# Three input transfers, their queues and waits, and four identity copies at the start of a cross-attention and mixture-of-experts kernel

## The chip, the cores and the metric

One Trainium2 chip, all 8 NeuronCores; each core computes one of the 8 batch elements and the cores exchange nothing. The metric is the device time in microseconds (us) of the slowest core. Engines are called PE (TensorE), ACT (ScalarE), DVE (VectorE), POOL (GpSimd) and SP (SyncE).

## What is computed

Per batch element x is 256 tokens x 128 features and the context ctx has the same shape. The reference, cut to what matters:

```python
x = x + xattn(layernorm(x), ctx, ctx, mask)      # 16 heads of width 8
x = x + ffn(layernorm(x))

# xattn: q = ln @ w_q.T + b_q, k = ctx @ w_k.T + b_k, v = ctx @ w_v.T + b_v
scores = einsum('bhtd,bhsd->bhts', qh, kh) / sqrt(8) + mask
out = softmax(scores) @ vh;  return out @ w_o.T + b_o

# ffn: sigmoid router over 16 experts (2 of 4 groups, then the top 4),
#      routed experts silu(x @ gate.T) * (x @ up.T) @ down.T, plus one shared expert
```

Everything is float32. The changed part prepares the first matmuls: the layer norm of x, the projections of keys and queries, and the constant matrices with which their rows are laid out.

## The kernel before

Each engine's program is written out by hand and runs in its own order; semaphores join the engines. The 256 tokens are two tiles of 128 (TT = 2). The work of a core goes through these stages:

- Loads. SP issues all input transfers one after the other on its one queue (lines 269 to 274): `x` (128 KB, into `x_in`), `front` (257 KB: b_q, b_k, ctx, w_k, w_q, into `front_sb`), `middle` (528 KB: mask, w_v, b_v, b_o, w_o, router, into `mid_sb`), `w_gate_up` in two parts (384 and 768 KB) and `w_down` (576 KB). It waits for nothing before the results are to be stored.
- Constants. POOL writes zeros, the 128x128 identity `ident` (lines 283 and 285), and the zero halves of four layout tiles `lay_k_high`, `lay_k_low`, `lay_q_high`, `lay_q_low` (line 290), then `v_ext` (lines 291 and 294). DVE's `lay_rows` (line 844) copies pieces of `ident` into the other halves of the four layout tiles: four copies of 128x256 at line 848, the first things that DVE does behind three small memsets. ACT loads its exponential table and runs one idle exponential (line 661).
- Layer norm of x. DVE's `norm_x` (line 824): statistics (822, 831), variance plus epsilon (833), the scaled query bias `bq_scaled`, which waits for `front` (835), and the centred x (838). POOL raises the variance to the power -0.5 (298), DVE multiplies (842). The result is `xn`.
- Projections. PE first runs matmuls on zeros to be busy (`keep_busy`, line 357; WARM_UP = 8 of 512 columns and BRIDGE = 4 of 256 columns, lines 568 and 569). Then, in this fixed order: `project_k` (365, waits for `front`), one more zero matmul, `turn_xn` for both tiles (401, waits for `xn`), one zero matmul, `project_q` (407, waits for ACT's copies of the turned `xn` and for `wq_scaled`, ACT line 748), `lay_keys(0)` (377 and 378, waits for the layout tiles), `lay_queries(0)` (391 and 394), `project_v` (414, waits for `middle`), and `scores(0)` (430, waits for `q_pack`, DVE line 868, and `k_pack`, ACT line 684).
- Attention. From `scores(0)` on, DVE takes the masked row maxima (887), POOL, ACT and DVE share the subtraction of the maxima, PE turns the scores (446), ACT takes exponentials (707), PE multiplies with the values (461). Four rounds of four units for each pair of head groups follow each other without a break.
- Output projection, second layer norm, router and experts follow to the end.

ACT's order at the start is: idle exponential, `wq_scaled` (748), `k_high` (670), the copies of the turned `xn` (680), `q_high` (676, needs `bq_scaled`), `k_pack` (684). DVE's is: layout copies, `norm_x`, `k_low` (856), `q_low` (862), `q_pack` (868), maxima. POOL needs `middle` for `x_bias` (315), which stands ahead of its first subtraction (304).

Of the kernel before, what the change touches and what calls it, by code (L numbers as in the profile page):

```python
# [17 lines left out]
H, HD = 16, 8  # L18
E, I = 16, 64
P = 128  # L20
# [13 lines left out]
COPIES = ROWS // HD  # L34

Q_HIGH, Q_LOW = slice(0, 2), slice(2, 4)
K_HIGH, K_LOW = slice(0, COPIES, 2), slice(1, COPIES, 2)
# [14 lines left out]
PARTS = 1 + E * I // ROUTED_PART  # L52
STAGES = TT * PARTS

WARM_UP, BRIDGE = 8, 4

WEIGHT_STEPS, ROUTE_STEPS = 10, 13

# [67 lines left out]
def build(nc, x, front, middle, w_gate_up, w_down, out):  # L126
    f32, f32r, bf16 = mybir.dt.float32, mybir.dt.float32r, mybir.dt.bfloat16
    ALU, ACT = mybir.AluOpType, mybir.ActivationFunctionType
    scale = float(1.0 / np.sqrt(np.float32(HD)))

    es = ExitStack()
    with es:
        def sb(name, shape, dt=f32):
            return es.enter_context(nc.sbuf_tensor(name, shape, dt))

        def sem(name):
            return es.enter_context(nc.semaphore(name))
# [6 lines left out]
        front_sb = sb("front_sb", [P, FRONT_N])  # L144
        mid_sb = sb("mid_sb", [P, MIDDLE_N])
        gate_up_t, down_t = sb("gate_up_t", [P, 2 * HIDDEN]), sb("down_t", [P, NC, D])
        b_q, b_k = front_sb[:, FRONT["b_q"]], front_sb[:, FRONT["b_k"]]
# [7 lines left out]
        ident = sb("ident", [P, P])  # L155
# [3 lines left out]
        wq_scaled, bq_scaled = sb("wq_scaled", [P, D]), sb("bq_scaled", [P, 1])  # L159
# [4 lines left out]
        q_high, q_low, k_high, k_low = (sb(name, [P, S], f32r) for name in ("q_high", "q_low", "k_high", "k_low"))  # L164
# [53 lines left out]
        x_loaded, front_loaded, mid_loaded = sem("x_loaded"), sem("front_loaded"), sem("mid_loaded")  # L218
        gate_up_loaded, down_loaded = sems("gate_up_loaded", 2), sem("down_loaded")
        zeros_ready, idle_ready, idle_done, pads_ready = sem("zeros_ready"), sem("idle_ready"), sem("idle_done"), sem("pads_ready")  # L220
        pool_const, ident_ready, v_zeroed = sem("pool_const"), sem("ident_ready"), sem("v_zeroed")
        lay_zeroed, lay_ready, bq_ready, be_ready, wq_ready = sem("lay_zeroed"), sem("lay_ready"), sem("bq_ready"), sem("be_ready"), sem("wq_ready")
# [24 lines left out]
        def copies_of(part):  # L247
            return lay[part][:].rearrange("p g (r c d) -> p (g r) c d", r=PER_QUAD, c=COPIES)
# [18 lines left out]
        @block.sync  # L267
        def _(sp):
            sp.dma_start(x_in[:].rearrange("p t d -> p (t d)"), x).then_inc(x_loaded, 16)
            sp.dma_start(front_sb[:], front).then_inc(front_loaded, 16)  # L270
            sp.dma_start(mid_sb[:], middle).then_inc(mid_loaded, 16)
            for n, cols in enumerate(GATE_UP_HALVES):
                sp.dma_start(gate_up_t[:, cols], w_gate_up[:, cols]).then_inc(gate_up_loaded[n], 16)
            sp.dma_start(down_t[:].rearrange("p c d -> p (c d)"), w_down).then_inc(down_loaded, 16)
            for t in range(TT):
                sp.wait_ge(y_ready, t + 1)
                sp.dma_start(out[:, t, :], y_sb[:, t, :]).then_inc(stored, 16)
            sp.wait_ge(stored, 16 * TT)
# [378 lines left out]
        @block.scalar  # L657
        def _(act):

            act.wait_ge(idle_ready, 1)  # L660
            nc.scalar.activation(idle[:], idle[:], ACT.Exp).then_inc(idle_done, 1)

            def idle_silu():

                act.wait_ge(idle_done, 1)
                nc.scalar.activation(idle[:], idle[:], ACT.Silu).then_inc(idle_done, 1)
# [73 lines left out]
            def keep_hidden(i):  # L740
# [3 lines left out]
                nc.scalar.copy(hid_t[:, t, chunks.start:chunks.stop, :].rearrange("p c s -> p (c s)"),  # L744
                               turn_banks[i % 2][:, 0:len(chunks) * P]).then_inc(hid_t_ready[i], 1)

            act.wait_ge(front_loaded, 16)
            nc.scalar.mul(wq_scaled[:], wq_t, scale).then_inc(wq_ready, 1)
            high_of_k()
# [66 lines left out]
        def _(dve):  # L816
# [4 lines left out]
            def stats_of(src, t, stats, step):  # L821
                nc.vector.bn_stats(stats[:, t, :], src[:, t, :]).then_inc(step, 1)

            def norm_x():

                dve.wait_ge(x_loaded, 16)
                for t in range(TT):
                    stats_of(x_in, t, stats1, ln1_step)
                for t in range(TT):
                    dve.wait_ge(ln1_step, t + 1)  # L830
                    nc.vector.bn_aggr(mv1[:, t, :], stats1[:, t, :]).then_inc(ln1_step, 1)
                dve.wait_ge(ln1_step, 2 * TT)
                nc.vector.tensor_scalar(var1[:], mv1[:, :, 1], EPS, None, ALU.add).then_inc(ln1_step, 1)
                dve.wait_ge(front_loaded, 16)
                nc.vector.tensor_scalar(bq_scaled[:], b_q, scale, None, ALU.mult).then_inc(bq_ready, 1)

                for t in range(TT):
                    nc.vector.tensor_scalar(xc[:, t, :], x_in[:, t, :], mv1[:, t, 0:1], None, ALU.subtract).then_inc(xc_ready, 1)
                dve.wait_ge(rstd1_ready, 1)
                for t in range(TT):  # L840
                    dve.wait_ge(xc_ready, t + 1)
                    nc.vector.tensor_scalar(xn[:, t, :], xc[:, t, :], rstd1[:, t:t + 1], None, ALU.mult).then_inc(xn_ready, 1)

            def lay_rows():

                dve.wait_ge(ident_ready, 1)
                for part, copies in (("k_high", K_HIGH), ("k_low", K_LOW), ("q_high", Q_HIGH), ("q_low", Q_LOW)):
                    nc.vector.tensor_copy(
                        copies_of(part)[:, :, copies, :],
                        ident[:].rearrange("p (h d) -> p h d", h=H).unsqueeze(2).to_broadcast([P, H, COPIES // 2, HD]))\  # L850
                        .then_inc(lay_ready, 1)

            def low_of_k():

# [200 lines left out]
            def result(t):  # L1055
# [4 lines left out]
                nc.vector.scalar_tensor_tensor(out=y_sb[:, t, :], in0=ps_down[t][1], scalar=e_rec[:, t:t + 1],  # L1060
                                               in1=x1_shared[:, t, :], op0=ALU.mult, op1=ALU.add).then_inc(y_ready, 1)

            lay_rows()
            norm_x()
            low_of_k()
            low_of_q(0)
# [134 lines left out]
```

## Time and profile before

| | before |
|---|---|
| time, median of 3 runs | 50.56 us (50.26 to 50.92) |
| time of the profiled execution | 50.16 us |
| its span, slowest core (core 4) | 48.3 us |
| spans of the eight cores | 47.9 to 48.3 us |
| busy share of PE, DVE, ACT, POOL | 86%, 76%, 61%, 50% |
| HBM read | 2.70 MB |

The span runs from the first to the last instruction of one core; the profiled execution's time has 1.9 us around it. Of the span, PE's busy share holds the zero matmuls too. The longest rows belong to the attention rounds; the first 10 us, which the change touches, hold the loads, the layer norm and the projections.

### The profile page before, as it was taken

The numbers are of one execution on the slowest core, as the hardware profiler recorded it, in microseconds if no ns is written. First come the engines' busy times: TensorE is split into PE (matmuls) and PEld (weight loads), VectorE is DVE, ScalarE is ACT, GpSimd is POOL, SyncE is SP. The second block draws the span as 40 slices with busy tenths as digits, with TensorE's granted clock in tenths as the row PEclk, the third lists the DMA queues.
The fourth block names the chain that finished last, engine by engine and source line by source line (L and its number), as shares of the span: only waits on it lengthen the run. The fifth ranks groups of instructions, "written<-read, shape, count | busy, mean of one in ns | idle before, by whom it ended". The sixth has DMA issues, their size and how long they took to land.

```text
span 48.3 us, 1161 instructions; the slowest of 8 cores (47.9 to 48.3 us)
## 1 busy us (share of the span) xinstructions
PE 41.8 (86%) x385; PEld 31.8 (66%) x385; DVE 36.7 (76%) x173; ACT 29.6 (61%) x71; POOL 24.0 (50%) x36
## 2 busy tenths in 40 slices
PE   2999998995999899899989799999979999979500
PEld 1334538773978488567858568968678889959400
DVE  1799743639999999999999994499996898891200
ACT  3800256508589999998995999754489193275000
POOL 3990602305974979879987989200445000730000
PEclk9999999999999999999999999999999999999997
DMA  0399899998200000000000000000000000001020
GB/s 0 102 235 99 166 243 315 300 342 329 107 0 7 14 0 0 0 0 0 0 14 0 0 0 0 0 7 0 0 0 0 0 0 14 0 0 54 0 59 3
DMA packets 1158, 2.91 MB, mean 60 GB/s; under 512 B 128, under 2 KB 512, under 8 KB 1152
## 3 DMA queue, kind: packets, MB, share of 16 engines
q1 hardware_dynamic: 1152, 2.84, 21.2%
q8 instruction: 3, 0.05, 0.4%
q14 instruction: 3, 0.02, 0.2%
HBM read 2.70 MB, written 0.13 MB: 59 GB/s over the span
## 4 chain that ended last, share of the span: by engine, by line
PE 52%; ACT 16%; DVE 13%; issue 6%; POOL 6%; DVEq 0%; ACTq 0%; POOLq 0%
PE ps_s L361 10%; PE ps_t L446 8%; ACT prob L707 8%; POOL sco L304 4%; PE ps_s L561 4%; PE ps_c L561 4%; PE ps_s L430 3%; PE ps_s L366 2%; DVE sco L887 2%; PE ps_o L546 2%; PE ps_s L526 2%; PE ps_c L394 2%; PE ps_t L546 2%; PE ps_s L522 2%; ACT gate_up_high L726 2%
## 5 line engine op out<-in xcount | busy, mean ns | idle before, releaser
L887 DVE CUSTOM_DVE_ANT_0 sco<-ps_s,mid_sb 128x256 f32<-128x256 f32 x32 | 11.4, 417 | 0.8 <-PE ps_s L430 0.8
L304 POOL TENSOR_TENSOR sco<-sco,mx 128x512 f32<-128x512 f32 (+1 forms) x9 | 8.9, 994 | 4.0 <-DVE mx L887 3.9
L446 PE MATMUL ps_t<-ident,sco 128*128 128x128 f32 x64 | 8.9, 277 | 1.2 <-ACT sco L697 0.7
L707 ACT ACTIVATE prob<-ps_t 128x512 f32<-128x512 f32 (+1 forms) x17 | 9.0, 571 | 1.2 <-PE ps_t L446 1.0
L446 PEld LDWEIGHTS ps_t<-ident,sco 128*128 128x128 f32 x64 | 7.0, 141 | 2.4 <-POOL sco L304 1.2
L322 POOL TENSOR_TENSOR gate_up_low<-gate_up_t,gate_up_high 128x512 fp32r<-128x512 f32 (+1 forms) x5 | 7.2, 1443 | 0.9 <-ACT gate_up_high L726 0.9
L361 PE MATMUL ps_s<-zeros 128*128 128x512 bf16 (+1 forms) x14 | 5.4, 550 | 0.9 <-POOL zeros L282 0.9
L461 PE MATMUL ps_o<-prob,v_ext 128*32 128x128 f32 x128 | 4.9, 278 | 0.3 <-ACT prob L707 0.3
L330 POOL TENSOR_TENSOR hid_w<-hid,e_w 128x256 f32<-128x256 f32 x4 | 2.6, 672 | 5.1 <-DVE hid L1017 5.1
L738 ACT ACTIVATE g_act<-ps_s,rstd 128x256 f32<-128x256 f32 (+1 forms) x8 | 3.5, 451 | 2.1 <-PE ps_s L526 2.1
L697 ACT ACTIVATE sco<-sco,mx 128x256 f32<-128x256 f32 x7 | 3.3, 509 | 1.8 <-DVE mx L887 1.8
L461 PEld LDWEIGHTS ps_o<-prob,v_ext 128*32 128x32 f32 x128 | 3.0, 109 | 1.6 <-ACT prob L707 0.9
L361 PEld LDWEIGHTS ps_s<-zeros 128*128 128x128 bf16 x14 | 1.9, 142 | 3.3 <-issue 2.2
L895 DVE TENSOR_TENSOR sco<-sco,mx 128x512 f32<-128x512 f32 x4 | 3.9, 972 | 0.1
L522 PE MATMUL ps_s<-gate_up_high,x_high 128*128 128x512 f32 (+1 forms) x9 | 3.6, 398 | 0.0
L526 PE MATMUL ps_s<-gate_up_high,x_low 128*128 128x512 f32 (+1 forms) x9 | 3.2, 357 | 0.0
L310 POOL TENSOR_TENSOR rstd<-var,neg_half 128x1 f32<-128x1 f32 x2 | 1.1, 553 | 4.1 <-DVE var L931 4.1
L523 PE MATMUL ps_s<-gate_up_low,x_high 128*128 128x512 f32 (+1 forms) x9 | 3.1, 341 | 0.0
L726 ACT CAST gate_up_high<-gate_up_t 128x512 fp32r<-128x512 f32 (+1 forms) x5 | 2.9, 575 | 0.0
L887 DVE DVE_READ_ACCUMULATOR2_ANT mx<- 128x1 f32 x32 | 2.6, 81 | 0.0
L561 PEld LDWEIGHTS ps_c<-down_t,hid_t 128*128 128x128 f32 x18 | 2.4, 191 | 0.2
L561 PE MATMUL ps_s<-down_t,hid_t 128*128 128x128 f32 x18 | 2.5, 275 | 0.0
(163 smaller groups left out, 92.4 us busy)
## 6 DMA issues: line engine op xcount, KB each, us to landing
gate_up_t<-w_gate_up SPq DMA_DIRECT2D x1, 768.0 KB, 9.3
down_t<-w_down SPq DMA_DIRECT2D x1, 576.0 KB, 10.3
mid_sb<-middle SPq DMA_DIRECT2D x1, 528.0 KB, 6.5
gate_up_t<-w_gate_up SPq DMA_DIRECT2D x1, 384.0 KB, 7.7
front_sb<-front SPq DMA_DIRECT2D x1, 257.0 KB, 4.1
x_in<-x SPq DMA_DIRECT2D x1, 128.0 KB, 2.2
out<-y_sb SPq DMA_DIRECT2D x2, 64.0 KB, 1.8
```

Source lines behind the costliest of these rows:

```text
L304: nc.gpsimd.tensor_tensor(sco[:, u, at], sco[:, u, at], mx[:, u, at].unsqueeze(2).to_broadcast([P, len(heads), S]), ALU.subtract).then_inc ...
L322: nc.gpsimd.tensor_tensor(gate_up_low[:, cols], gate_up_t[:, cols], gate_up_high[:, cols].bitcast(f32), ALU.subtract).then_inc(weights_low, 1)
L361: nc.tensor.matmul(bank[:, 0:cols], zeros[:].to_broadcast([P, P]), zeros[:].to_broadcast([P, cols]), start=True, stop=True)
L446: last = nc.tensor.transpose(ps_t[u % 2][:, at:at + P], sco[:, u, n, k * P:(k + 1) * P], ident[:])
L461: last = nc.tensor.matmul(ps_o[r * ROWS:(r + 1) * ROWS, n * P:(n + 1) * P], v_ext[:, k, g * PER_QUAD + r, :], prob[:, first + r // 2, r % ...
L522: nc.tensor.matmul(out, x2_high[:, t, :], gate_up_high[:, cols], start=True, stop=False)
L526: last = nc.tensor.matmul(out, x2_low[:, t, :], gate_up_high[:, cols], start=False, stop=True)
L561: last = nc.tensor.matmul(ps_down[t][min(p, 1)], hid_t[:, t, c, :], down_t[:, c, :], start=(c < 2), stop=(c == 0 or c == NC - 1))
L707: last = nc.scalar.activation(prob[:, u, at].rearrange("p n k s -> p (n k s)"), ps_t[u % 2][:, at.start * S:at.stop * S], ACT.Exp, scale=sign)
L726: nc.scalar.copy(gate_up_high[:, cols], gate_up_t[:, cols]).then_inc(weights_high, 1)
L887: nc.vector.tensor_tensor_reduce(out=sco[:, u, m, :], in0=ps_s[r][:, n * S:(n + 1) * S], in1=mask_sb[:, t, :], scale=1.0, scalar=LOWEST, o ...
L895: nc.vector.tensor_tensor(sco[:, u, at], sco[:, u, at], mx[:, u, at].unsqueeze(2).to_broadcast([P, len(heads), S]), ALU.subtract).then_inc ...
```

## The change

SP no longer issues `front`. Between `x` and `middle` it waits until `x` has landed, and so `middle`, both parts of `w_gate_up` and `w_down` are issued behind that wait. ACT issues `front` on its own queue, as its first instruction, after POOL's memset of the identity tile. The four copies out of `ident` into the layout tiles go from DVE to ACT, behind the idle exponential and ahead of `wq_scaled`. On DVE `bq_scaled`, with its wait for `front`, moves from ahead of the centred x to behind `xn`. On PE, BRIDGE goes from 4 to 2: two zero matmuls of 256 columns less ahead of `project_k`.

```diff
-WARM_UP, BRIDGE = 8, 4
+WARM_UP, BRIDGE = 8, 2
...
         def _(sp):
             sp.dma_start(x_in[:].rearrange("p t d -> p (t d)"), x).then_inc(x_loaded, 16)
-            sp.dma_start(front_sb[:], front).then_inc(front_loaded, 16)
+            sp.wait_ge(x_loaded, 16)
             sp.dma_start(mid_sb[:], middle).then_inc(mid_loaded, 16)
...
         def _(act):
 
+            act.wait_ge(pool_const, 1)
+            act.dma_start(front_sb[:], front).then_inc(front_loaded, 16)
             act.wait_ge(idle_ready, 1)
             nc.scalar.activation(idle[:], idle[:], ACT.Exp).then_inc(idle_done, 1)
+
+            def lay_rows():
+
+                act.wait_ge(ident_ready, 1)
+                for part, copies in (("k_high", K_HIGH), ("k_low", K_LOW), ("q_high", Q_HIGH), ("q_low", Q_LOW)):
+                    nc.scalar.copy(
+                        copies_of(part)[:, :, copies, :],
+                        ident[:].rearrange("p (h d) -> p h d", h=H).unsqueeze(2).to_broadcast([P, H, COPIES // 2, HD]))\
+                        .then_inc(lay_ready, 1)
...
+            lay_rows()
             act.wait_ge(front_loaded, 16)
...
                 nc.vector.tensor_scalar(var1[:], mv1[:, :, 1], EPS, None, ALU.add).then_inc(ln1_step, 1)
-                dve.wait_ge(front_loaded, 16)
-                nc.vector.tensor_scalar(bq_scaled[:], b_q, scale, None, ALU.mult).then_inc(bq_ready, 1)
-
                 for t in range(TT):
...
+                dve.wait_ge(front_loaded, 16)
+                nc.vector.tensor_scalar(bq_scaled[:], b_q, scale, None, ALU.mult).then_inc(bq_ready, 1)
...
-            lay_rows()
             norm_x()
```

ACT's instructions at the start of its program, first before the change (the letter L and a number are the line, then the operation, what is written and what is read):

```order
L657 UNCONDITIONAL_BRANCH
L661 ACT_TABLE_LOAD
L661 ACTIVATE idle<-idle 128x1
L748 ACTIVATE wq_scaled<-front_sb 128x128
L670 ACTIVATE k_high<-ps_s,front_sb 128x256
```

and the same place on ACT after it:

```order
L657 UNCONDITIONAL_BRANCH
L661 DMA front_sb<-front 128x514
L663 ACT_TABLE_LOAD
L663 ACTIVATE idle<-idle 128x1
L669 CAST lay_k_high<-ident 128x32x8
L669 CAST lay_k_low<-ident 128x32x8
L669 CAST lay_q_high<-ident 128x16x16
L669 CAST lay_q_low<-ident 128x16x16
L760 ACTIVATE wq_scaled<-front_sb 128x128
L681 ACTIVATE k_high<-ps_s,front_sb 128x256
```

The table load now stands behind the issue of `front`, and the four copies stand between the idle exponential and `wq_scaled`. DVE's start, after the change:

```order
L831 MEMSET e_pad 128x40
L834 BN_STATS stats<-x_in 128x6 x2
L843 BN_AGGR mv<-stats 128x2 x2
L845 TENSOR_SCALAR var<-mv 128x2
L847 TENSOR_SCALAR xc<-x_in,mv 128x128 x2
L851 TENSOR_SCALAR xn<-xc,rstd 128x128 x2
L853 TENSOR_SCALAR bq_scaled<-front_sb 128x1
```

The statistics of x now follow right behind the memsets, where four copies stood between them, and `bq_scaled` is behind `xn` instead of behind `var`.

## Rows read from the trace of the kernel before

**Rows 1.** The page: span, and the chain that ended last by engine.
```profile
span 48.3 us, 1161 instructions; the slowest of 8 cores (47.9 to 48.3 us)
...
PE 52%; ACT 16%; DVE 13%; issue 6%; POOL 6%; DVEq 0%; ACTq 0%; POOLq 0%
```
**Rows 2.** Timeline of core 4, DVE and POOL: start us, us, engine, line, operation, out<-in.
```profile
1.55 2.04 DVE L848 CAST lay_k_high<-ident 128x256 fp32r<-128x256 f32 x1 [0.58 <-POOL ident L285]
...
2.49 0.96 POOL L291 MEMSET v_ext<- 128x1024 f32 x1
...
3.95 0.28 DVE L848 CAST lay_q_low<-ident 128x256 fp32r<-128x256 f32 x1
4.15 0.47 DVE L822 BATCH_NORM_STATS2 stats<-x_in 128x6 f32<-128x128 f32 x2
...
5.89 0.48 DVE L842 TENSOR_SCALAR xn<-xc,rstd 128x128 f32<-128x128 f32 x2
```
**Rows 3.** Timeline of core 4, PE.
```profile
0.90 4.45 PE L361 MATMUL ps_s<-zeros 128*128 128x512 bf16 x12 [0.90 <-POOL zeros L282]
...
5.29 1.22 PE L366 MATMUL ps_s<-front_sb 128*128 128x256 f32 x2
...
6.73 0.28 PE L401 MATMUL ps_o<-ident,xn 128*128 128x128 f32 x1
...
7.46 0.68 PE L407 MATMUL ps_s<-xn_t,wq_scaled 128*128 128x128 f32 x4
...
9.15 0.66 PE L414 MATMUL ps_o<-mid_sb,front_sb 128*128 128x128 f32 x4
...
9.92 0.51 PE L430 MATMUL ps_s<-k_pack,q_pack 32*128 32x256 f32 x8
```
**Rows 4.** Timeline of core 3, PE.
```profile
5.04 0.70 PE L366 MATMUL ps_s<-front_sb 128*128 128x256 f32 x2 [0.26 <-DMA front_sb<-front]
...
6.31 0.30 PE L401 MATMUL ps_o<-ident,xn 128*128 128x128 f32 x1 [0.35 <-DVE xn L842]
...
8.74 0.66 PE L414 MATMUL ps_o<-mid_sb,front_sb 128*128 128x128 f32 x4
...
9.52 0.50 PE L430 MATMUL ps_s<-k_pack,q_pack 32*128 32x256 f32 x8
```
**Rows 5.** Timeline of core 5, PE.
```profile
5.13 1.03 PE L366 MATMUL ps_s<-front_sb 128*128 128x256 f32 x2
...
6.32 0.30 PE L401 MATMUL ps_o<-ident,xn 128*128 128x128 f32 x1
```
**Rows 6.** DMA issues of core 4: KB each, us from issue to landing.
```profile
mid_sb<-middle SPq DMA_DIRECT2D x1, 528.0 KB, 6.5
...
front_sb<-front SPq DMA_DIRECT2D x1, 257.0 KB, 4.1
x_in<-x SPq DMA_DIRECT2D x1, 128.0 KB, 2.2
```
**Rows 7.** DMA issues of core 3.
```profile
mid_sb<-middle SPq DMA_DIRECT2D x1, 528.0 KB, 6.7
...
x_in<-x SPq DMA_DIRECT2D x1, 128.0 KB, 2.7
```
**Rows 8.** DMA issues of core 5.
```profile
mid_sb<-middle SPq DMA_DIRECT2D x1, 528.0 KB, 6.0
...
front_sb<-front SPq DMA_DIRECT2D x1, 257.0 KB, 2.8
```
**Rows 9.** DMA of core 4 from 1 to 3 us, 40 slices of 0.05 us.
```profile
GB/s 0 0 0 0 0 0 0 0 0 0 0 0 0 0 0 0 82 102 123 41 82 184 266 369 348 307 246 226 185 247 144 0 0 0 0 0 41 123 123 329
```
**Rows 10.** Timeline of core 4, SP's issues and ACT.
```profile
0.74 1.28 ACT L661 ACT_TABLE_LOAD   x1 [0.74 <-PEq L1194]
0.74 0.37 SPq L269 DMA_DIRECT2D x_in<-x  x1
...
1.17 0.43 SPq L270 DMA_DIRECT2D front_sb<-front  x1
...
1.64 0.42 SPq L271 DMA_DIRECT2D mid_sb<-middle  x1
```
**Rows 11.** ACT's weight copies by line: duration ns min/median/max.
```profile
L726 ACT CAST gate_up_high<-gate_up_t x5: 407/621/624, 14.6 to 27.6; 128x512 fp32r<-128x512 f32 x4, 128x256 fp32r<-128x256 f32 x1
```
**Rows 12.** Spans of three cores.
```profile
core 0: 48.0 us, clock 0.989
...
core 3: 48.2 us, clock 1.000
core 4: 48.3 us, clock 0.993
```

More of the change, by code:

```diff
@@ L842, in norm_x @@
                     nc.vector.tensor_scalar(xn[:, t, :], xc[:, t, :], rstd1[:, t:t + 1], None, ALU.mult).then_inc(xn_ready, 1)
[L844 to L851, printed above, removed]
+                dve.wait_ge(front_loaded, 16)
+                nc.vector.tensor_scalar(bq_scaled[:], b_q, scale, None, ALU.mult).then_inc(bq_ready, 1)
             def low_of_k():
```

## The prediction

> **What bounds the kernel now.** I read the page first, then the spans of the cores, then the timeline of the first 11 us on every core, then the DMA issues of every core. The page says that the chain that ended last is mostly PE's (52%), with ACT, DVE and POOL taking turns [rows 1]; from `scores(0)` on it runs through the attention rounds without a pause that the change could reach. So what the change is worth is how much earlier `scores(0)` can start. It starts at 9.92 us on core 4, the slowest, and at 9.52 on core 3 [rows 3, 4]; of the other six, five are within 0.02 of core 3 and one is at 9.74. What stands in front of it is three chains that meet on PE, whose order is fixed.
>
> The first is x's chain. DVE starts the statistics of x at 4.15 though x landed at 0.74 + 2.2 = 2.94, because the layout copies stand ahead, the first of them 2.04 us long where the last takes 0.28 [rows 2, 6, 10]. It ends just after POOL's long memset does (2.49 + 0.96 = 3.45). From the statistics to `xn` it is 5.89 - 4.15 = 1.74 us, and on core 3 PE turns `xn` at 6.31 after a wait that ended with `xn` [rows 4]; seven of eight cores turn it between 6.31 and 6.42.
>
> The second is front's chain with PE's own clock. On core 5 front landed at 1.17 + 2.8 = 4.0 and `project_k` still started at 5.13 only, behind the zero matmuls [rows 5, 8]; on core 4 it landed at 1.17 + 4.1 = 5.3, as the zero matmuls ended [rows 3, 6]. The zero matmuls have 8 x 512 + 4 x 256 = 5120 columns in 4.45 us, 0.87 ns a column, which is PE at its lower level of 1.2 GHz. `project_k` takes 1.22 us on core 4 and 0.70 on core 3 [rows 3, 4]: PE came to 2.4 GHz between. On core 4 the turn at 6.73 waited for this chain, not for `xn`.
>
> The third is middle's chain. It landed at 1.64 + 6.5 = 8.1 on core 4, 8.3 on core 3 and 7.6 to 7.7 on core 5 [rows 6, 7, 8, 10], and `project_v`, which needs it, starts at 8.74 or 9.15 [rows 3, 4]. Nothing waits on it now except POOL's `x_bias`; its slack is 0.4 to 1.1 us.
>
> **The change part by part.**
>
> *Layout copies off DVE.* The statistics start when x has landed, 3.0 instead of 4.15 (2.7 + 0.74 = 3.45 on core 3, where x came later [rows 7]; one more core is like it). `xn` then starts at 3.0 + 1.74 = 4.75 (5.2), and PE could turn it 6.31 - 5.87 = 0.44 later, at 5.2 (5.65): up to 1.1 us earlier. POOL's power needs POOL free at 3.75; its memsets end by 3.7. `bq_scaled` behind `xn` is done at 5.4, and is wanted only by `q_high`, behind `project_q`. Zero for it.
>
> *Layout copies on ACT.* Its start is now: issue of front, 1.0 to 1.45 (0.43 as on SP [rows 10]), table load 1.28, idle exponential 0.2, so 2.95. A copy of this size from and to SBUF takes ACT 0.41 [rows 11]; four of them, unoverlapped, 1.65: done at 4.6. Bounds: 0.3 each as a small one gives 4.15; 2.04 for the first, as on DVE, gives 6.2. `wq_scaled` follows (0.3), and the first who waits for ACT is `k_high`, at 5.4 to 5.9. I take 4.6, hidden; at the upper bound it would cost `k_high` about 0.5 us and `project_q` nothing more.
>
> *Front on ACT's queue, middle held.* Front is issued at 1.0 instead of 1.17. Middle no longer runs into it: on core 5 it landed 2.8 us after its issue, on core 4 4.1 with the same bytes ahead [rows 6, 8], so the spread is contention. Alone it should land at 1.0 + 2.8 = 3.8 to 4.0 everywhere (upper bound, as on core 4: 5.1).
>
> *BRIDGE.* Two matmuls of 256 columns less are 512 x 0.87 ns = 0.44 us at the lower level. `project_k` can start at 5.13 - 0.44 = 4.7, and front is there. On a core whose clock has risen late, as core 4's, the turn follows 6.73 - 5.29 = 1.44 later, at 6.14; `project_q` 0.73 to 0.85 after it, 6.9 to 7.0; and `scores(0)` 9.92 - 7.46 = 2.46 after that: 9.35 to 9.45. On a core that is at 2.4 GHz early, as core 3, `project_k` starts near 4.4, takes 0.7, and the turn is at 5.3; `scores(0)` could be at 8.5.
>
> *Middle's wait.* This is the added wait. Behind it on SP stand middle, both parts of w_gate_up and w_down; they are issued at 3.0 (3.5 where x is late) instead of 1.64, 1.3 to 1.9 us later. The weights are first read at 14.6 us [rows 11], some 4 us after the first part lands, so of these only middle matters. Its landing after the change is not in the trace. An upper bound is its old time from issue, 6.0 to 6.7 [rows 7, 8]: 9.0 to 10.2. A lower bound is front's 2.8 for 257 KB plus the other 271 KB at the 300 GB/s that the slices reach [rows 9], 0.9: 6.7. Nearest is core 5: middle flowed there once front had left, and landed 7.65 - 4.0 = 3.65 after front had. From an empty queue bytes move 1.8 - 0.74 = 1.05 after the issue [rows 9, 10], and landing comes some 0.4 after the last of them, so middle takes 3.65 + 0.4 + 1.05 = 5.1 from its issue: it lands at 8.1, and at 8.6 where x is late. `project_v` then holds PE: its four matmuls take 0.66 and `scores(0)` follows 0.6 behind the landing, at 8.7 or 9.2, with `q_pack` long ready.
>
> *Sum.* On each core `scores(0)` starts at the later of PE's chain (8.5 to 9.45) and middle's (8.7 to 9.2). The slowest goes from 9.92 to 9.4, the middle of the eight from 9.52 to about 9.1: 0.4 to 0.5 less. Of the 0.4 between cores 0 and 4 at `scores(0)` 0.3 were left at the end [rows 12], so I count 0.4. The profiled execution's 50.16 becomes 49.75, its span 48.3 becomes 47.9. The profiled execution was 0.4 under the median of the runs shown, so the forecast of the median is 50.56 - 0.4 = 50.15.
>
> A transfer that is moved to another queue gains less than it looks. In the trace x's bytes flow from 1.8 to 2.5 us [rows 9], and front, behind it in one queue, starts after them; with a queue of its own front would come in at 1.0 + 1.05 = 2.05, amid x. If the two share evenly from there, the 80 KB of x that are left take twice their 0.4 us, x lands 0.3 to 0.4 later, and with it `xn` and middle: 8.5 and 9.0, `scores(0)` 9.1 to 9.6, 50.35 us. The Trainium skill has this as a rule (DMA: Bandwidth & Descriptors, "Issuing engines are not separate DMA queues"): transfers issued from several engines run on the same 16 DMA engines and interleave, and only issue time is saved. By it the gain of front's earlier issue is paid by x.
>
> **The rivals.**
>
> *A. Middle becomes the bound and the kernel is slower.* Place: PE at `project_v`, waiting for middle. It decides from the point where middle lands after 9.3 on some core (9.92 - 0.6). For it: the time is the slowest core's, two of eight cores have x late, and middle's old 6.0 to 6.7 from issue hides unknown stalls; x may be delayed by front as above. With 6.4 from an issue at 3.6 it lands at 10.0, `scores(0)` at 10.6, 0.7 later: 51.2. Against: much of the old time was spent behind front.
>
> *B. No difference.* PE's late clock holds the slowest core (0.44 gained) and late middle another, and together they end within 0.1 of before: 50.5. For it: the 0.40 that separate core 4 from the others were worth 0.3 only.
>
> *C. The whole of x's gain.* Middle, alone on the engines, lands by 7.6, and all cores have PE at 2.4 GHz early: `scores(0)` at 8.4 to 8.6, 1.0 to 1.3 earlier, 49.4. Against: 5120 columns at the lower level on core 4, and that all eight must have it.
>
> *D. The change doesn't do what it says*: front lands as late as before (5.1) because its contention was with the other cores' transfers and not with middle. Then `project_k` starts at 5.1, only cores bound by `xn` gain, core 4 nothing: 50.5. This I count into B.
>
> **How the numbers follow.** Forecast (0.1 to 0.9 us faster) 0.50; B with D 0.17; A 0.20; C 0.13. The measurement of this kernel tells about 2%, 1.0 us, from no change. Faster by over that: C, nearly all, and a little of the forecast: 0.13. Slower by over that needs middle after 10.3 us: 0.06. Within: 0.81. The range leaves out half of C and the far part of A: 49.5 to 51.0.
>
> **What would show it.** Right: statistics of x near 3.0 us; front landed by 4.1 on all cores; `project_k` at 4.7 or earlier; ACT's copies done before 5; PE waiting for DMA at `project_v`, with middle landed between 8.0 and 8.8; `scores(0)` on the slowest core at 9.2 to 9.5. Wrong: middle landing beyond 9.3, x landing beyond 3.6 on most cores, or a copy on ACT much over 0.4 us that keeps `k_high` waiting.

## The result and the profile after

| | before | changed |
|---|---|---|
| time, median of 20 runs | 50.25 us | 50.07 us |
| ratio of the compared runs, 95% interval | | 0.994 [0.9914, 0.9965] |
| ratio in a second job (12 runs) | | 0.9912 [0.9873, 0.9952] |
| median span of all cores in all runs | 48.1 us (75 executions, those beside the experiments) | 47.3 us (20 executions) |
| median span of the slowest core of a run | 48.5 us | 47.9 us |

The change makes the kernel 0.3 us faster (0.6%, 0.9% in the second job), inside the 2% that count as no change. In some executions one core was much longer than the other seven; the ratios leave these out, the first profiled execution below (time 50.79) among them.

The spans fell by more than the time: 0.8 us for the typical core and 0.6 for the slowest of the eight, where the time fell by 0.2 to 0.4. The traces show where the two part. SP issues the last store of `out` on these slowest cores (before, the second execution of the changed kernel, and split_middle, an experiment below) at:

```profile
45.91 0.34 SPq L277 DMA_DIRECT2D out<-y_sb  x1
```

```profile
45.40 0.34 SPq L277 DMA_DIRECT2D out<-y_sb  x1
```

```profile
45.13 0.34 SPq L279 DMA_DIRECT2D out<-y_sb  x1
```

Their `scores(0)` start at 9.92, 9.38 and 9.11, so all three are 36.0 us behind it. What comes after the last store's issue differs by kernel, in every profiled core and in every run:

| kernels (experiments below) | `scores(0)` to the last store's issue | from there to the span's end | time minus the slowest span |
|---|---|---|---|
| before, copies_on_dve, only_bridge_two | 36.0 | 2.3 to 2.8 | 1.8 to 1.9 |
| changed, no_hold, front_on_sp, bridge_four, front_later, late_middle | 36.0; on two cores 36.6 and 38.5 | 1.9 to 2.0 | 2.1 to 2.3 |
| split_on_sp, split_middle, split_on_sp_four | 36.0 | 1.9 to 2.0 | 1.8 to 1.9 |

So about 0.5 us of what each core's span gained lies behind the last store's issue, and the time gives 0.35 of it back outside the spans. Nothing in the change was meant to act there, and no run shows the cause of either.

Two profiled executions of the changed kernel are used: the first (span 48.6 us) and the one of the second job (span 47.4 us, time 49.53), which I call the second. The chain of the second, by engine:

```profile
PE 37%; DMA 17%; ACT 16%; DVE 13%; POOL 6%; issue 5%; DVEq 0%; ACTq 0%
```

DMA had no share of the chain before [rows 1]. The start of this chain, on core 6, the slowest, in order of time (start us, us, what), shows what it is:

```profile
0.74 2.58 DMA x_in<-x
...
3.33 5.36 DMA mid_sb<-middle
...
8.74 0.71 PE ps_o L414 x4
9.45 0.47 PE ps_s L430 x8
```

Two transfers, one waiting for the other, and then `project_v` and `scores(0)`: what this core's first 9 us hang on is the wait that the change added. The same core's PE timeline, against [rows 3] and [rows 4]:

```profile
4.66 0.60 PE L366 MATMUL ps_s<-front_sb 128*128 128x256 f32 x2
...
5.51 0.30 PE L401 MATMUL ps_o<-ident,xn 128*128 128x128 f32 x1
...
6.26 0.68 PE L407 MATMUL ps_s<-xn_t,wq_scaled 128*128 128x128 f32 x4
...
8.74 0.71 PE L414 MATMUL ps_o<-mid_sb,front_sb 128*128 128x128 f32 x4 [0.62 <-DMA mid_sb<-middle]
9.38 0.51 PE L430 MATMUL ps_s<-k_pack,q_pack 32*128 32x256 f32 x8
```

The turn is at 5.51 where it was at 6.31, 0.8 earlier, and then PE waits 0.62 us for middle. `scores(0)` at 9.38 is 0.14 ahead of the 9.52 of before. Core 4 of the same execution is the other kind, a core whose clock rose late:

```profile
2.92 0.49 DVE L834 BATCH_NORM_STATS2 stats<-x_in 128x6 f32<-128x128 f32 x2 [1.95 <-DMA x_in<-x]
...
4.66 0.48 DVE L851 TENSOR_SCALAR xn<-xc,rstd 128x128 f32<-128x128 f32 x2 [0.45 <-POOL rstd L298]
4.71 1.06 PE L366 MATMUL ps_s<-front_sb 128*128 128x256 f32 x2
...
5.99 0.42 PE L401 MATMUL ps_o<-ident,xn 128*128 128x128 f32 x1
...
9.32 0.51 PE L430 MATMUL ps_s<-k_pack,q_pack 32*128 32x256 f32 x8
```

The statistics start as x lands, 1.2 us earlier than in [rows 2], and `xn` is ready when PE has not even finished `project_k`: this core is bound by PE, whose `project_k` takes 1.06 us here and 0.60 on core 6, which had come to 2.4 GHz. (The profile's granted clock stands at 1.00 throughout this start; the level is read from the durations.) On ACT (core 6) the issue of front, the table load and the copies are:

```profile
1.00 0.38 ACTq L661 DMA_DIRECT2D front_sb<-front  x1
...
1.42 1.28 ACT L663 ACT_TABLE_LOAD   x1 [1.42 <-POOL ident L283]
...
2.82 0.39 ACT L669 CAST lay_k_high<-ident 128x256 fp32r<-128x256 f32 x1
...
3.73 0.40 ACT L669 CAST lay_q_low<-ident 128x256 fp32r<-128x256 f32 x1
4.03 0.30 ACT L760 ACTIVATE wq_scaled<-front_sb 128x128 f32<-128x128 f32 x1
```

Each copy takes 0.40 us and the next starts 0.3 after it. POOL's memsets run until 3.64, so the first three are beside them: nothing like the 2.04 us of DVE's first one. In the first execution x and middle were later on every second core. Core 3's DMA issues there (KB each, us from issue to landing), against [rows 7]:

```profile
mid_sb<-middle SPq DMA_DIRECT2D x1, 528.0 KB, 6.2
front_sb<-front ACTq DMA_DIRECT2D x1, 257.0 KB, 3.4
x_in<-x SPq DMA_DIRECT2D x1, 128.0 KB, 3.0
```

and core 2's:

```profile
mid_sb<-middle SPq DMA_DIRECT2D x1, 528.0 KB, 4.2
front_sb<-front ACTq DMA_DIRECT2D x1, 257.0 KB, 2.5
x_in<-x SPq DMA_DIRECT2D x1, 128.0 KB, 2.2
```

Middle is issued when x has landed, so core 3's came at 3.81 + 6.2 = 10.0 and core 2's at 2.91 + 4.2 = 7.1. Their `scores(0)` started at 10.66 and 8.48, and the spans of that execution end the same 2.2 us apart:

```profile
core 2: 46.4 us, clock 1.000
core 3: 48.6 us, clock 1.000
```

### The profile page after: what moved, and what is told of

The parts are those of the page before. It is cut to its first block, busy times and chain, and to the rows that moved or that the text cites. A ratio compares the mean times of both kernels' runs of the same rounds, so it can differ in the third digit from the quotient of the medians.

```text
span 48.6 us, 1157 instructions; the slowest of 8 cores (46.4 to 48.6 us)
## 1 busy us (share of the span) xinstructions
PE 41.4 (85%) x383; PEld 31.6 (65%) x383; DVE 34.1 (70%) x169; ACT 30.8 (63%) x75; POOL 23.9 (49%) x36
## 4 chain that ended last, share of the span: by engine, by line
PE 36%; DMA 19%; ACT 16%; DVE 12%; POOL 6%; issue 5%; DVEq 0%; ACTq 0%
DMA mid_sb<-middle 13%; PE ps_t L446 8%; ACT prob L718 8%; DMA x_in<-x 6%; POOL sco L304 4%; PE ps_s L561 4%; PE ps_c L561 4%; PE ps_s L430 3%; DVE sco L889 2%; PE ps_o L546 2%; PE ps_s L526 2%; PE ps_t L546 2%; PE ps_s L522 2%; ACT gate_up_high L737 2%; PE ps_s L523 2%
## 5 line engine op out<-in xcount | busy, mean ns | idle before, releaser
L315 POOL TENSOR_TENSOR x_bias<-x_in,mid_sb 128x256 f32<-128x256 f32 x1 | 0.7, 723 | 4.5 <-DMA mid_sb<-middle 4.5
```

## The experiments

All variants start from the changed kernel unless the text says otherwise. The first four ran on one chip beside 35 runs of the kernel before, the next four on another beside 23, the last three beside 17.

**no_hold: the wait of SP for x taken away.**

```diff
-            sp.wait_ge(x_loaded, 16)
```

> The changed kernel without SP's wait for x: middle is issued right behind x, near 1.2 us. Theory M (middle's held issue sets the slowest cores): middle lands between 7 and 8.3 us on every core instead of up to 10, no core waits for it at project_v, scores(0) starts by PE's chain between 8.9 and 9.5 on all cores; spans of all cores 46.8 to 47.5, median time 49.4 to 49.7. Rival F (the wait protects front): front runs into middle again and lands at 4.5 to 5.3 on most cores, project_k starts after 4.9 there, spans 47.4 to 47.9, time 50.0 to 50.3, not faster than the changed kernel.

Measured: ratio 1.0026 [0.9976, 1.0076], and the median of all 12 runs is 51.62 us. The gain is gone. Theory M fell as stated here, and rival F held, with later landings than it named but on half of the cores only: front landed between 3.8 and 4.2 on four cores and between 5.8 and 6.2 on the other four. Core 0's DMA issues and PE:

```profile
mid_sb<-middle SPq DMA_DIRECT2D x1, 528.0 KB, 7.3
front_sb<-front ACTq DMA_DIRECT2D x1, 257.0 KB, 5.2
```

```profile
6.22 0.70 PE L365 MATMUL ps_s<-front_sb 128*128 128x256 f32 x2 [1.30 <-DMA front_sb<-front]
...
10.19 0.51 PE L429 MATMUL ps_s<-k_pack,q_pack 32*128 32x256 f32 x8
```

With both on their way at once, front took 5.2 us here and middle 7.3, each longer than ever before [rows 6], and `project_k` started at 6.22; on the four other cores front took 2.8 to 3.2 with middle just as near behind it. The added wait costs, but what it protects is worth more.

**front_on_sp: front back on SP behind x, the wait for x behind both.**

```diff
             sp.dma_start(x_in[:].rearrange("p t d -> p (t d)"), x).then_inc(x_loaded, 16)
+            sp.dma_start(front_sb[:], front).then_inc(front_loaded, 16)
             sp.wait_ge(x_loaded, 16)
...
-            act.wait_ge(pool_const, 1)
-            act.dma_start(front_sb[:], front).then_inc(front_loaded, 16)
```

> The changed kernel, but front is issued by SP behind x, and the wait for x stands behind both. Theory X (front on its own queue delays x, and with it middle, on every second core): x lands at 2.8 to 3.2 on all cores (3.5 to 3.9 on four cores in the changed kernel), middle is issued by 3.2 everywhere and lands before 8.5, time 49.5 to 49.8. Rival P (two cores share a memory and x is late on one of each pair whatever the queue): x still lands at 3.4 or later on some cores, middle still beyond 8.5 there, time 50.0 to 50.2 as with the change.

Measured: ratio 0.9914 [0.9875, 0.9954]. x landed at 2.7 to 2.9 on all eight cores, as theory X has it. One execution is not enough for that: with front on SP x still took 2.9 us on a core of only_bridge_two and 2.8 on one of the kernel before. Counted over all profiled executions, x took 2.5 us or more on 29 of 56 cores where ACT issued front at 1.0, and on 6 of 40 where SP issued it behind x. So front beside it makes x late more often, and is not the only thing that does. And front, behind x in one queue, landed at 5.1 to 5.3 on five cores, and middle still at 8.9 on two. Core 1:

```profile
mid_sb<-middle SPq DMA_DIRECT2D x1, 528.0 KB, 6.0
front_sb<-front SPq DMA_DIRECT2D x1, 257.0 KB, 3.9
x_in<-x SPq DMA_DIRECT2D x1, 128.0 KB, 2.1
```

What x gained front gave back. The intervals of the two placements overlap, also with the second job of the changed kernel: which queue front is on makes no difference that the ratios can tell. But 4 of these 12 executions had a core or two at 48.7 to 49.2 us; 3 of 32 of the changed kernel had a core that long.

ACT loads its table at 0.73 again here, and so all four copies ran beside POOL's memsets (2.14 to 3.44): they took 0.39 to 0.40 each.

**copies_on_dve: the four copies back on DVE, ahead of the statistics.** The four `nc.scalar.copy` of `lay_rows` become `nc.vector.tensor_copy`, and `lay_rows()` is called ahead of `norm_x()` again.

> The changed kernel with the four layout copies back on DVE, ahead of the statistics. Theory (x's chain bound most cores before, and moving the copies is what gives the gain): the first copy takes 2.0 us again, statistics start at 4.15, xn at 5.8 to 5.9 and the turn at 6.3, scores(0) at 9.5 or later on all cores; no core under 47.6 us, median time 50.3 to 50.6, slower than the changed kernel by 0.3 to 0.5. Rival (PE's zero matmuls and middle bound anyway): time within 0.1 of the changed kernel.

Measured: ratio 0.998 [0.9944, 1.0016], spans 47.9 to 48.3, as before the change. Core 0's timeline:

```profile
1.54 2.05 DVE L849 CAST lay_k_high<-ident 128x256 fp32r<-128x256 f32 x1 [0.57 <-POOL ident L285]
...
5.88 0.48 DVE L841 TENSOR_SCALAR xn<-xc,rstd 128x128 f32<-128x128 f32 x2 [0.45 <-POOL rstd L298]
...
6.31 0.30 PE L401 MATMUL ps_o<-ident,xn 128*128 128x128 f32 x1 [0.65 <-DVE xn L841]
...
9.52 0.50 PE L430 MATMUL ps_s<-k_pack,q_pack 32*128 32x256 f32 x8
```

From the turn on every time of [rows 4] is back to 0.01 us, with front early (`project_k` at 4.71) and the short bridge in place, and PE waits up to 1.26 us for `xn`. The copies' place on DVE was what bound most cores; without moving them, the rest of the change gives nothing. Of the 0.61 us between this profiled execution and the second one of the changed kernel, though, only 0.28 is at the slowest `scores(0)` (9.66 for 9.38); 0.33 comes behind the last store's issue. One of the 12 executions, 54.42 us with core 7 at 52.6, was not profiled.

**bridge_four: BRIDGE back at 4.** One number: `WARM_UP, BRIDGE = 8, 4`.

> The changed kernel with BRIDGE back at 4. Theory: project_k starts at 5.13 instead of 4.71 on all cores, scores(0) on cores that don't wait for middle is 0.3 to 0.4 later, their spans too (47.4 to 47.7); the slowest core, which waits for middle, is hardly touched, so the time rises by 0.1 only. Rival (PE's chain bounds the slowest core): the time rises by 0.3 to 0.4.

Measured: ratio 0.9958 [0.9916, 0.9999], between the changed kernel's two ratios and 1; the cost of the two matmuls, if any, is under what the interval tells. On core 6, which came late to 2.4 GHz, `project_k` starts at 5.13 and `scores(0)` at 9.47; on others, already fast, it starts at 4.4 to 5.1. The theory's small cost agrees, and so would none.

The profiled execution took 53.02 us, and it shows something else. On core 1 middle landed at 9.7, PE waited 1.44 us for it, and `scores(0)` started at 10.37, earlier than on core 3 of the first execution of the changed kernel; yet its span is 50.8 us. In stretches (busy us with counts for PE, PEld, DVE, ACT and POOL, then granted clock, DMA share, GB/s):

```profile
8.00:11.60 3.60, 2.16 (x22) 1.77 (x21) 0.99 (x4) 0.31 (x2) 0.72 (x1) 1.00 0.93 260
11.60:18.00 6.40, 5.89 (x33) 5.18 (x33) 5.00 (x24) 3.32 (x9) 3.48 (x5) 0.50 0.28 113
18.00:24.00 6.00, 5.73 (x94) 4.12 (x92) 4.82 (x26) 5.84 (x13) 4.10 (x4) 0.96 0.01 1
```

For 6.4 us the granted clock was 0.50, the level of 1.2 GHz, and the last store was issued 38.5 us after `scores(0)` and not 36.0: 2.5 us lost behind a wait of 1.44. The changed kernel has BRIDGE 2 and had one such execution in 20 and one in 12, with one core at 50.2 to 50.4 and a mean clock of 0.93 as here (0.933).

**again: the changed kernel, beside the next three.**

> The changed kernel itself, beside its variants on one chip. Ratio to the kernel before 0.990 to 0.997. Theory X: x lands at 3.4 or later on three or more cores and early on the rest, as in its first profile; middle lands before 7.9 on the early ones and after 8.2 on the late ones, and the slowest span belongs to a core with late middle.

Measured: ratio 0.9912 [0.9873, 0.9952]. x landed at 3.4 to 3.5 on two cores and at 3.1 to 3.3 on four, not at 3.4 or later on three: the delay of x varies from run to run. Middle landed at 6.9 to 8.7, latest on core 6, the slowest.

**front_later: ACT issues front at 1.55, behind the finished identity.**

```diff
-            act.wait_ge(pool_const, 1)
+            act.wait_ge(ident_ready, 1)
```

> The changed kernel, but ACT waits for the finished identity, not for its memset, and so issues front at 1.55 instead of 1.0. Theory X (it is the overlap in time of front with x that delays x, not the queue as such): x lands at 2.7 to 3.0 on all cores, front at 4.2 to 4.6 and later where middle meets it, middle before 8.5 on most cores; time within 0.2 of the changed kernel or up to 0.2 under it. Rival Q (a second queue delays x whatever the time): x still lands at 3.4 or later on three or more cores.

Measured: ratio 0.9956 [0.9885, 1.0028], median of all runs 51.09. x landed at 2.8 to 3.3. Rival Q's late x (3.4 or later on three cores) did not come, but theory X's 2.7 to 3.0 came on three cores only, and the changed kernel's 2.9 to 3.5 in the same job is close: one execution each does not decide between the two. Front landed at 4.3 to 5.2 and on four cores PE had to wait for it, as far as 5.33. 10 of the 12 executions are over 50.8 us, where 1 of 12 of the changed kernel was. Half a microsecond of head start for front is worth more than the ratio tells.

**late_middle: SP waits for front too before it issues middle.**

```diff
             sp.wait_ge(x_loaded, 16)
+            sp.wait_ge(front_loaded, 16)
```

> The changed kernel, but SP holds middle until front has landed too, about 4.1 to 4.5 instead of 3.0 to 3.9. Theory M (middle's landing sets the slowest core's scores(0)): middle lands 0.5 to 1.2 later on the early cores and on the late ones alike, between 8.5 and 10.5; every core waits for it at project_v; scores(0) between 9.1 and 11; spans 47.5 to 49, time 50.5 to 51.3, 0.4 to 1.2 over the changed kernel. Rival C (middle's speed is set by what runs beside it: alone it catches up): middle lands at the old times and the time stays within 0.2.

Measured: median 53.03 us (51.82 to 54.92), 3 us over the changed kernel. Middle landed at 7.6 to 10.4, its issue 0.7 to 1.1 behind x's landing. Theory M has the direction, but not the rest: only three cores waited for middle by 0.7 us or more, since on four it took 3.7 to 4.1 from its issue, and the cost is three times what was expected. The profiled execution is the fastest of the seven (51.82 us); its slowest core, core 3, shows a part of the cost. PE and the stretches of its span, as above:

```profile
10.42 0.71 PE L415 MATMUL ps_o<-mid_sb,front_sb 128*128 128x128 f32 x4 [1.87 <-DMA mid_sb<-middle]
11.06 0.75 PE L431 MATMUL ps_s<-k_pack,q_pack 32*128 32x256 f32 x8
```

```profile
8.50:11.00 2.50, 0.63 (x5) 0.52 (x4) 0.42 (x1) 0.00 (x0) 0.55 (x1) 1.00 1.04 261
11.00:14.50 3.50, 3.50 (x23) 3.20 (x22) 2.53 (x15) 1.48 (x3) 1.77 (x3) 0.52 0.90 358
14.50:18.00 3.50, 3.50 (x45) 2.76 (x44) 3.47 (x14) 3.01 (x8) 2.06 (x4) 0.99 0.06 22
```

PE was busy 0.63 of 2.50 us while it waited for middle, and in the next 3.5 us its granted clock was 0.52, which is the level of 1.2 GHz: 23 matmuls where the following 3.5 us held 45. From `scores(0)` to the last store's issue it took 36.6 us instead of 36.0. A late middle is paid twice, as a wait and as a slower PE behind it: 0.6 us on this core, 2.5 on core 1 of bridge_four. The other six executions have one to three cores at 50.4 to 52.7 us with mean clocks of 0.90 to 0.93. They were not profiled, so that they are the same is inferred. Waits of 0.96 us (core 5 here) and 1.28 us (core 3 of the changed kernel's first execution) left the granted clock at 1.00.

**split_on_sp: front on SP, and middle in two transfers.** The columns of `middle` are put in the order w_v, b_v, b_o, mask, w_o, router, b_e, and SP issues the first 640 (with the mask of the first tile) ahead of the other 416:

```diff
-            sp.dma_start(mid_sb[:], middle).then_inc(mid_loaded, 16)
+            sp.dma_start(mid_sb[:, 0:FIRST_OF_MIDDLE], middle[:, 0:FIRST_OF_MIDDLE]).then_inc(mid_loaded, 16)
+            sp.dma_start(mid_sb[:, FIRST_OF_MIDDLE:], middle[:, FIRST_OF_MIDDLE:]).then_inc(mid2_loaded, 16)
...
+                if u == PAIRS:
+                    dve.wait_ge(mid2_loaded, 16)
```

and PE waits for `mid2_loaded` at `project_o(0)`, DVE at `half_bias`.

> Front issued by SP behind x and the wait for x behind both, and middle in two transfers: first w_v, b_v, b_o and the mask of the first tile (320 KB), then the mask of the second tile, w_o, router and b_e (208 KB), for which DVE waits at the ninth unit's maxima and PE at the output projection. Theory M: project_v no longer waits, since the first part lands at 7.0 to 8.0 on all cores (8.9 on two cores with the whole of middle); scores(0) at 8.6 to 9.5 by PE's chain; the slowest span 47.3 to 47.5, time 49.5 to 49.9, ratio 0.985 to 0.990. Rival S (stalls at the start of middle set its landing, not its bytes): the first part lands less than 0.4 earlier than the whole did, ratio 0.990 to 0.995.

Measured: ratio 0.9828 [0.9752, 0.9904] from few runs; the median of all 7 is 50.34. The first part landed at 6.3 to 8.1 and no core waited for it. But front was late (5.0 to 5.8 on seven cores), and one core took 49.2 us where the other seven took 46.9 to 47.8. On PE that core, core 7, shows:

```profile
5.81 1.22 PE L369 MATMUL ps_s<-front_sb 128*128 128x256 f32 x2 [0.89 <-DMA front_sb<-front]
...
8.12 1.20 PE L410 MATMUL ps_s<-xn_t,wq_scaled 128*128 128x128 f32 x4
...
11.22 0.51 PE L433 MATMUL ps_s<-k_pack,q_pack 32*128 32x256 f32 x8
```

The zero matmuls had ended 0.89 us before front came, and `project_q` still took 1.20 us at 8.12, where it takes 0.68 at 2.4 GHz. By these durations PE was at the lower level some 3 us longer than on any core of [rows 3] or [rows 4] (the granted clock stands at 1.00 here too), and `scores(0)` came at 11.22.

**split_middle: the changed kernel, front on ACT, with middle in the same two transfers.**

> The changed kernel (front on ACT's queue, SP waits for x) with middle in two transfers, 320 KB (w_v, b_v, b_o, mask of the first tile) ahead of 208 KB. Theory M (middle's landing sets the slowest cores): the first part lands at 6.5 to 8.0 on all cores instead of 6.6 to 10, no core waits at project_v by more than 0.2, scores(0) at 8.5 to 9.4, slowest span 47.2 to 47.5, time 49.3 to 49.7, ratio 0.982 to 0.988, and no core whose granted clock falls behind middle. Rival S (its stalls and not its bytes set the landing): the first part lands after 8.5 on some cores, ratio as with the change, 0.991 to 0.994.

Measured: 49.06 us median, all runs between 48.90 and 49.25, ratio 0.9768 [0.972, 0.9816]: faster than both kernels, though whether by over 2% than the one before the interval leaves open. The spans of the eight cores are 46.9 to 47.1. Core 0, the slowest, has x as late as core 3 above, and its DMA issues are:

```profile
mid_sb<-middle SPq DMA_DIRECT2D x1, 320.0 KB, 3.2
front_sb<-front ACTq DMA_DIRECT2D x1, 257.0 KB, 3.3
mid_sb<-middle SPq DMA_DIRECT2D x1, 208.0 KB, 3.3
x_in<-x SPq DMA_DIRECT2D x1, 128.0 KB, 3.0
```

The part that `project_v` needs lands at 3.73 + 3.2 = 6.9, and PE comes to it without a wait:

```profile
5.90 0.30 PE L403 MATMUL ps_o<-ident,xn 128*128 128x128 f32 x1 [0.44 <-DVE xn L855]
...
8.34 0.66 PE L416 MATMUL ps_o<-mid_sb,front_sb 128*128 128x128 f32 x4
9.11 0.51 PE L432 MATMUL ps_s<-k_pack,q_pack 32*128 32x256 f32 x8
```

Over the cores the first part landed at 5.9 to 7.8 and `scores(0)` at 8.9 to 9.1. Theory M, in the form that the bytes of middle ahead of `project_v` set the slowest cores, held; rival S fell. The slowest spans came at 47.1 to 47.4, as expected, and the time 0.2 under its range. That is the other term: of the 0.62 us between the second execution of the changed kernel and this one, 0.27 is at the slowest `scores(0)` (9.38 to 9.11), and 0.35 comes behind the last store's issue, where the split was not meant to act.

**split_on_sp_four: split_on_sp with BRIDGE 4.**

> Split middle and front on SP's queue, as split_on_sp, but BRIDGE back at 4. Theory G (a gap on PE between the zero matmuls and a late front keeps PE at 1.2 GHz for long: one core of split_on_sp came to 2.4 GHz at 10 us only and took 49.2 us): the two zero matmuls fill the gap until 5.1, single cores of 48.5 us and more become rare (under 2 in 10 executions; 4 of 7 of split_on_sp were over 50.3 us), median 49.6 to 49.9. Rival (those executions have another cause): as many executions over 50.3 as with split_on_sp.

Measured: 49.76 us median (49.61 to 49.81), ratio 0.9896 [0.9855, 0.9937]. None of 6 runs was over 50.3, where 4 of 7 were without the two matmuls; `scores(0)` is at 8.8 to 10.0. It costs 1.3% against split_middle, which has front early.

**only_bridge_two: the kernel before with BRIDGE 2 and nothing else.**

> The kernel before with BRIDGE 2 and nothing else. Front still lands at 4.0 to 5.3, so the zero matmuls end 0.2 to 0.6 before it on most cores. Theory G: no gain anywhere (xn at 5.9 bounds the turn at 6.3), fast executions at ratio 0.998 to 1.003, and a fifth or more of the executions over 51 us, with one core at 49 us or more that came to 2.4 GHz late. Rival (the gap doesn't matter to the clock): the same time as before in all executions, 50.1 to 50.6.

Measured: ratio 0.9998 [0.9957, 1.0038]: no gain, as `xn` at 5.9 bounds the turn. 6 of 12 executions were over 51 us (6 of 75 with the kernel before), with one to three cores at 49.2 to 49.7. The count agrees with theory G, but the execution that was profiled is not one of them, so that their clock rose late is inferred from core 7 above and not shown.

## Why the prediction was right, and where it was not

**The size.** Forecast 50.15 us and 0.4 faster; measured 50.07, and 0.3 faster in the first comparison, 0.4 in the second. The sum had the right parts, but two that it did not have stand behind the last store's issue and nearly cancel: the spans end 0.5 earlier, and the time adds 0.35 outside them. The slowest span of the compared runs fell by 0.7 us on average (48.5 to 47.8), and by 0.8 in the second job. Take 0.5 off, and by this estimate the slowest `scores(0)` came 0.2 to 0.3 earlier, not the 0.5 that was forecast. That the total still fits is in part luck.

**Layout copies off DVE** held: statistics at x's landing, `xn` 1.74 later, and without this part nothing is left of the gain (copies_on_dve). **Copies on ACT** took the 0.4 each that was forecast; they overlap, and so were done at 4.1 and not 4.6, and were hidden.

**Front and BRIDGE** held nearly to the digit in the second execution: front landed at 3.9 to 4.1, `project_k` started at 4.71 for 4.7 on the cores with a late clock, and their `scores(0)` at 9.32 for 9.35; a core with an early clock (core 1 of that execution) reached 8.57 for 8.5. In the first execution front landed at 3.5 to 4.9, after the forecast's 4.1 on five cores, and still reached PE in time on all but one.

**x beside front.** Two cores with x late was the wrong count, and 0.3 to 0.4 of delay too little. x took up to 3.1 us from its issue in the first execution, and 2.0 to 2.2 with front behind it on SP (front_on_sp). The working has a slip here too: in [rows 9] some 20 KB of x have moved by 2.05, so about 110 KB are left and not 80. The forecast weighed a rule of the Trainium skill (DMA: Bandwidth & Descriptors, "Issuing engines are not separate DMA queues"), that another queue shares the same engines. The traces agree: its price was up to about 1 us on x and nothing that the ratios can tell, as front gained by it about as much as x lost.

**Middle's wait.** The step "middle takes 5.1 from its issue" gave about the middle of a spread that it did not have: 4.0 to 5.4 in the second execution, 3.6 to 6.2 in the first. It took one core of the kernel before and let no byte of middle move until front had landed, which no row shows. `scores(0)` of the slowest core was forecast at 9.4: it was 9.38 in the second and 10.66 in the first. Rival A was there in single executions, at its place and with its landing and start (10.0 and 10.66 for its 10.0 and 10.6; the time was 50.79 for its 51.2), but not often enough to decide the comparison.

**From `scores(0)` to the end** I counted 0.3 for 0.4. It passes on whole: 2.2 us apart at `scores(0)`, 2.2 at the end, and 36.0 us to the last store's issue on every core whose clock did not fall. The tenth that was missing in [rows 12] lies in the last store, which took 2.49 us to the span's end on core 0 and 2.39 on core 4. That this last part would itself change with the kernel, and that the time has 2.2 us around the span and not 1.9, the forecast did not have.

**Not foreseen at all:** that the wait for middle, when it gets long, lowers PE's clock behind it (late_middle, bridge_four), and that a front later than the zero matmuls keeps it low (core 7 of split_on_sp). The forecast named the clock only as what holds a core before front. Rival D, a front as late as before, fell: front landed at 3.5 to 4.9, and no_hold, which lets middle run beside it, brought landings of 5.8 to 6.2 back on four cores.

What stays open: why middle takes 4.0 us on one core and 6.2 on another, why x was late on every second core in one execution and on two in another, and why the last store's landing and the time outside the spans differ by kernel. Nothing was tried on that.

## What to carry to other kernels

A time that is the slowest core's gains what the worst transfer lets it: look at the landings of all cores, not at the median one. Holding back a large transfer so that a small one gets through can be worth it, but then send first only the bytes that the next stage reads; here that turned 0.6 to 0.9% into 2.3%, though 0.35 us of that step, 0.7%, lies outside the spans and is not explained. Set the time beside the spans before a gain is put down to a stage. And count a wait of the PE twice: once for its length, once for the clock that it may cost afterwards.

## What the runs showed of the hardware that I had not expected

- The same copy of 128x256 took DVE 2.05 us while POOL's memsets ran and 0.27 to 0.32 after them; on ACT, beside the same memsets, it took 0.39 to 0.40 (front_on_sp).
- After a stretch with 0.63 us of PE work in 2.50, the granted clock was 0.52 for the next 3.5 us. On another core it was 0.50 for 6.4 us after a wait of 1.44, and cost 2.5 us.
- Two transfers of 257 and 528 KB issued 0.16 us apart took 4.8 to 5.2 and 6.9 to 7.9 us on four cores, 2.8 to 3.2 and 6.0 to 6.3 on the other four. With the second issued some 2 to 3 us after the first they took 2.5 to 3.9 and 3.6 to 6.2.
- The time minus the slowest core's span was 1.8 to 1.9 us in every run of six kernels and 2.1 to 2.3 in every run of six others that differ from them by a few instructions.
